# Diagonal blocks of a Gram matrix in two or three passes, and the last output store in one or two pieces

**Trace summary.** The page is one execution under the profiler, slowest core; times in us unless marked ns, Lnnn a source line. Parts: engine busy times, 40 slices in busy tenths (PEclk is TensorE's granted clock), DMA queues, the critical chain, the costliest instruction groups (busy, mean ns, idle before and its releaser), DMA issues.

```text
span 62.5 us, 1136 instructions; the slowest of 8 cores (55.6 to 62.5 us)
## 1 busy us (share of the span) xinstructions
PE 58.5 (94%) x310; PEld 53.6 (86%) x310; DVE 40.2 (64%) x89; ACT 30.7 (49%) x60; POOL 1.6 (3%) x7
## 2 busy tenths in 40 slices
PE   2999999999999999999999999999999999999910
PEld 3999999999999889999988998888888888888900
DVE  0039394999949499975999789700848644444730
ACT  3733434944789594067786934823899300000000
POOL 3100000000000032000000000000000000000000
PEclk9999999888888888888888888888888888888885
DMA  0699899987999995530000000000000044444462
GB/s 0 153 286 135 254 286 332 312 174 289 392 373 159 165 246 203 210 159 13 10 0 0 0 0 0 0 0 0 0 0 0 0 168 168 168 176 176 168 243 93
DMA packets 4614, 8.61 MB, mean 138 GB/s; under 512 B 640, under 2 KB 1024, under 8 KB 4608
## 3 DMA queue, kind: packets, MB, share of 16 engines
q1 hardware_dynamic: 4032, 7.62, 42.9%
q10 hardware_dynamic: 576, 0.92, 4.0%
HBM read 6.43 MB, written 2.10 MB: 137 GB/s over the span
## 4 chain that ended last, share of the span: by engine, by line
PE 94%; DVE 1%; issue 0%; DVEq 0%
PE bank L650 36%; PE bank L689 20%; PE bank L663 9%; PE bank L655 9%; PE bank L659 6%; PE bank L717 6%; PE bank L779 5%; PE bank L671 1%; PE bank L679 1%; DVE ZT L516 1%; PE bank L761 0%; DVEq L515 0%; DVEq L514 0%
## 5 line engine op out<-in xcount | busy, mean ns | idle before, releaser
L650 PE MATMUL bank<-Z_high,L_high 128*128 128x512 f32 (+1 forms) x36 | 11.4, 404 | 0.0
L516 DVE SCALAR_TENSOR_TENSOR ZT<-bank,scale,X 128x512 f32<-128x512 f32 (+1 forms) x9 | 6.2, 692 | 5.4 <-PE bank L650 5.3
L650 PEld LDWEIGHTS bank<-Z_high,L_high 128*128 128x128 f32 x36 | 7.6, 218 | 1.3
L655 PE MATMUL bank<-Z_high 128*128 128x390 f32 (+1 forms) x32 | 8.3, 356 | 0.0
L663 PE MATMUL bank<-Z_low,Z_high 128*128 128x384 f32 (+1 forms) x32 | 8.2, 348 | 0.0
L272 ACT CAST Z_high<-ZT 128x512 fp32r<-128x512 f32 (+1 forms) x8 | 4.8, 596 | 5.3 <-DMA ZT<-ctxT_dram 5.2
L650 PE MATMUL bank<-Z_high,L_low 128*128 128x512 f32 (+1 forms) x18 | 7.3, 404 | 0.0
L689 PE MATMUL bank<-X_high,thetaT_high 128*128 128x512 f32 x16 | 7.1, 446 | 0.0
L689 PE MATMUL bank<-X_low,thetaT_high 128*128 128x512 f32 x16 | 6.9, 433 | 0.0
L689 PE MATMUL bank<-X_high,thetaT_low 128*128 128x512 f32 x16 | 6.9, 432 | 0.0
L404 DVE TENSOR_TENSOR Z_low<-ZT,Z_high 128x512 fp32r<-128x512 f32 x8 | 5.5, 685 | 1.9 <-ACT Z_high L272 1.9
(11 more groups left out here) (84 smaller groups left out, 101.2 us busy)
## 6 DMA issues: line engine op xcount, KB each, us to landing
ZT<-ctxT_dram SPq DMA_DIRECT2D x8, 256.0 KB, 6.2
X<-x_dram SPq DMA_DIRECT2D x8, 256.0 KB, 12.4
out_dram<-ZT SPq DMA_DIRECT2D x4, 256.0 KB, 2.1
out_dram<-ZT ACTq DMA_DIRECT2D x3, 256.0 KB, 2.4
thetaT<-theta_wT_dram SPq DMA_DIRECT2D x1, 512.0 KB, 8.4
phiT<-phi_wT_dram SPq DMA_DIRECT2D x2, 256.0 KB, 9.8
gT<-g_wT_dram SPq DMA_DIRECT2D x1, 512.0 KB, 15.1
wT<-w_wT_dram SPq DMA_DIRECT2D x1, 512.0 KB, 15.5
```

Source lines behind the costliest of these rows:

```text
L516: nc.vector.scalar_tensor_tensor(out=stage[:, j, start:start + size], in0=bank[OUT_BANK[n]][:, 0:size], scalar=scale[:, j:j + 1], in1=X[:, ...
L650: last = nc.tensor.matmul(dst, stationary(s), moving(m), start=(n == 0 and q == 0), stop=(n == len(blocks) - 1 and q == len(PASSES) - 1))
L655: nc.tensor.matmul(s_bank(i), Z_high[:, n, i, 0:P], Z_high[:, n, S_BLOCKS[i], :], start=(n == 0), stop=False)
```

**Timings so far.**

| what | value |
|---|---|
| time, median of 3 runs | 64.03 us (63.93 to 64.05) |
| the profiled execution: its time, its span | 63.99 us, 62.5 us |
| PE busy (matmul) | 58.5 us, 94% of the span |
| DVE busy, ACT busy | 40.2 us, 30.7 us |
| PE's waits, all together | 1.1 us, once, ahead of the warm-up matmuls |
| chain that ended last, by engine | PE 94%, DVE 1% |
| span and granted TensorE clock of core 0 (slowest) | 62.5 us, 0.839 |
| the same of core 2 | 55.6 us, 1.000 |

**Computes.**

```python
# x, x_2 = ctx: (8, 512, 1024) float32; theta_w, phi_w, g_w: (256, 512); w_w: (512, 256)
g_x = (einsum('oc,bcn->bon', g_w, x_2) + g_b[None, :, None]).transpose(0, 2, 1)
theta_x = (einsum('oc,bcn->bon', theta_w, x) + theta_b[None, :, None]).transpose(0, 2, 1)
phi_x = einsum('oc,bcn->bon', phi_w, x_2) + phi_b[None, :, None]
W = einsum('bnc,bcm->bnm', theta_x, phi_x) / 1024
y = einsum('bnm,bmc->bnc', W, g_x).transpose(0, 2, 1)
wy = einsum('oc,bcn->bon', w_w, y) + w_b[None, :, None]
out = bn_gamma * (wy - bn_mean) * rsqrt(bn_var + 1e-5) + bn_beta + x
```

**Patch.** Rows 2 and 3 of S now get the third pass (low by high) for their diagonal block too, so `gram_low` streams 256 columns where it streamed 128 in those rows (16 matmuls), and their diagonal blocks are no longer transposed, added and scaled. Rows 0 and 1 keep two passes. The low parts are stored in six blocks per chunk where there were eight. ScalarE and VectorE run their steps in a changed order, and the first chunk is rounded as one block by ScalarE and three by VectorE, where it was two and two. The last output tile is stored as two halves of 64 partitions, one by each queue. Parts that only rename or re-index are left out.

```diff
-    OFF_BLOCKS = [slice(1, 3), slice(2, 4), slice(3, 4), slice(0, 1)]
-    KEPT_OF_ROW = [slice(0, 3), slice(3, 6), slice(6, 8), slice(8, 10)]
-    KEPT_MIRRORED = [1, 2, 4, 5, 7, 8]
-    KEPT_DIAGONAL = [0, 3, 6, 9]
-    LOW_AT = [1, 4, 3, 6]
-    LOW_OF_ROW = [slice(5, 2, -1), slice(0, 7, 3), slice(7, 5, -1), slice(1, 3)]
+    TWO_PASS_ROWS = 2
+    THIRD_PASS = [slice(1, 3), slice(2, 4), slice(2, 4), slice(0, 4, 3)]
+    THIRD_AT = [slice(1, 3), slice(1, 3), slice(0, 2), slice(0, 2)]
+    KEPT_IN_ROW = [slice(0, 3), slice(0, 3), slice(1, 2), slice(0, 1)]
+    KEPT_OF_ROW = [slice(0, 3), slice(3, 6), slice(6, 7), slice(7, 8)]
+    KEPT_MIRRORED = [1, 2, 4, 5, 6, 7]
+    KEPT_DIAGONAL = slice(0, 4, 3)
+    LOW_AT = [1, 2, 4, 5]
+    LOW_OF_ROW = [slice(0, 5, 2), slice(3, 6), slice(4, 6), slice(1, 6, 4)]
     PAIRS = [slice(0, 2), slice(2, 4), slice(4, 6)]
     PAIR_NEEDS_ROWS = [1, 2, 4]
-    DIAGONAL_PAIRS = CB // 2
     T_ORDER = [1, 2, 0, 3]
-    T_BLOCKS = {1: [0, 1, 2, 3], 2: [0, 1, 3, 2], 0: [0, 1, 2, 3], 3: [1, 2, 0, 3]}
-    S_BANK, MIRROR_BANK, DIAGONAL_BANK = [0, 1, 2, 3], [4, 5, 4], [6, 5]
+    T_BLOCKS = {1: [0, 1, 2, 3], 2: [0, 1, 2, 3], 0: [0, 1, 2, 3], 3: [1, 2, 0, 3]}
+    S_BANK, MIRROR_BANK, DIAGONAL_BANK = [0, 1, 2, 3], [4, 5, 4], 6
...
-        Z_low = sb("Z_low", [P, NB, 2 * CB, P], f32r)
+        Z_low = sb("Z_low", [P, NB, CB + TWO_PASS_ROWS, P], f32r)
...
         def low_blocks(n):
-            at = Z_low[:, n, LOW_AT[0]:LOW_AT[0] + 2 * 3, :]
-            return at.rearrange("p (b q) c -> p b q c", q=3)[:, :, 0:3:2, :]
+            return Z_low[:, n, :, :].rearrange("p (a q) c -> p a q c", q=3)[:, :, 1:3, :]
         def doubled_blocks(n):
-            at = Z_low[:, n, 5:8, :]
-            return bass.AP(tensor=at.tensor, offset=at.offset, ap=[at.ap[0], [-5 * P, 2], [2 * P, 2], [1, P]])
-        def s_off(t, i):
-            return t[:, i, OFF_BLOCKS[i], :]
-        def s_diagonal(t, g):
-            first = 2 * g * (CB + 1)
-            return t[:, :, :, :].rearrange("p a b c -> p (a b) c")[:, first:first + CB + 2:CB + 1, :]
+            return Z_low[:, n, 0:4:3, :]
+        def s_three_passes(t, i):
+            return t[:, i, THIRD_PASS[i], :]
+        def s_diagonal(t):
+            return t[:, :, :, :].rearrange("p a b c -> p (a b) c")[:, 0:CB + 2:CB + 1, :]
...
+        def store_half(queue, half):
+            j, start, size = OUT_TILES[-1]
+            at = start % BANK
+            part = slice(half * P // 2, (half + 1) * P // 2)
+            row = j * P + half * P // 2
+            queue.wait_ge(out_ready, len(OUT_TILES))
+            queue.dma_start(out[start // BANK, row:row + P // 2, at:at + size],
+                            stage[part, j, start:start + size]).then_inc(out_stored, 16)
         block = ctx.enter_context(nc.Block())
@@ -248,9 +256,10 @@
                 load_x(n)
             load_weights(W_W, w_wT)
-            for n in range(0, len(OUT_TILES), 2):
+            for n in range(0, len(OUT_TILES) - 1, 2):
                 store(sp, n)
-            sp.wait_ge(out_stored, 16 * len(OUT_TILES))
+            store_half(sp, 0)
+            sp.wait_ge(out_stored, 16 * (len(OUT_TILES) + 1))
...
-                of = slice(0, HB) if n == 0 else slice(0, CB)
+                of = slice(0, 1) if n == 0 else slice(0, CB)
...
-            for n in range(7):
+            for n in range(6):
                 round_z(n)
             root_variance()
+            round_z(6)
             round_z(7)
             round_weights(THETA_W)
             round_x(0)
-            round_x(1)
             keep_s(0)
             round_s(0)
+            round_x(1)
             round_x(2)
             keep_s(1)
             round_x(3)
-            round_s(1)
+            keep_s(2)
             round_mirror(0)
             round_phi(0)
             round_mirror(1)
-            keep_s(2)
             keep_s(3)
-            round_diagonal(0)
+            round_diagonal()
             round_phi(1)
+            round_s(1)
             round_s(2)
+            round_mirror(2)
+            round_theta(0)
             round_s(3)
-            round_mirror(2)
-            round_diagonal(1)
-            round_t(0)
             round_weights(G_W)
-            round_t(1)
             round_x(4)
-            round_t(2)
+            for n in range(3):
+                round_t(n)
             round_phi_sum()
             round_x(5)
-            round_theta(0)
+            shift_x(0)
+            shift_x(1)
+            round_t(3)
             round_x(6)
-            round_t(3)
             round_x(7)
             round_theta(1)
             read_phi_sum()
             round_weights(W_W)
+            shift_x(2)
             round_m(0)
-            shift_x(0)
             round_m(1)
-            shift_x(1)
-            shift_x(2)
+            shift_x(3)
+            shift_x(4)
             round_l(0)
             round_l(1)
-            for n in range(3, 6):
+            round_theta(2)
+            for n in range(5, 8):
                 shift_x(n)
-            round_theta(2)
             round_theta(3)
-            shift_x(6)
-            shift_x(7)
-            for n in range(1, len(OUT_TILES), 2):
+            for n in range(1, len(OUT_TILES) - 1, 2):
                 store(act, n)
+            store_half(act, 1)
...
-                nc.vector.tensor_copy(Z_high[:, 0, HB:CB, 0:P], z_blocks(0)[:, HB:CB, :]).then_inc(z_first_rounded, 1)
+                nc.vector.tensor_copy(Z_high[:, 0, 1:CB, 0:P], z_blocks(0)[:, 1:CB, :]).then_inc(z_first_rounded, 1)
...
             double_z(3)
+            scales(1)
+            scales(2)
             split_z(4)
-            scales(1)
+            scales(3)
             double_z(4)
+            scales(4)
             split_z(5)
-            scales(2)
-            scales(3)
+            scales(5)
+            double_z(5)
             split_z(6)
-            double_z(5)
+            split_z(7)
             double_z(6)
-            scales(4)
-            split_z(7)
-            scales(5)
             double_z(7)
+            scales(6)
+            scales(7)
             split_weights(THETA_W)
             split_x(0)
-            split_x(1)
+            scales(8)
+            read_zsum(0)
             split_s(0)
-            read_zsum(0)
-            split_x(2)
-            split_x(3)
+            for n in range(1, 4):
+                split_x(n)
             split_mirror(0)
-            add_diagonal(0)
+            add_diagonal()
+            split_phi(0)
             split_mirror(1)
+            split_diagonal()
+            split_phi(1)
+            split_s(1)
             read_zsum(1)
-            split_phi(0)
-            split_diagonal(0)
-            split_phi(1)
-            add_diagonal(1)
-            split_s(1)
+            split_mirror(2)
             split_s(2)
-            scales(6)
             read_zsum(2)
-            split_mirror(2)
-            split_diagonal(1)
+            scales(9)
             read_zsum(3)
+            whole_t(0)
+            sum_phi(0)
             split_s(3)
-            sum_phi(0)
-            whole_t(0)
             sum_phi(1)
-            scales(7)
             whole_t(1)
             sum_phi(2)
             whole_t(2)
-            scales(8)
             sum_phi(3)
+            scales(10)
             split_t(0)
-            split_weights(G_W)
             split_t(1)
             whole_t(3)
             split_phi_sum()
+            split_weights(G_W)
+            split_x(4)
             split_t(2)
             split_t(3)
-            scales(9)
-            for n in range(4, 7):
-                split_x(n)
+            split_x(5)
+            split_x(6)
             whole_m(0)
             split_x(7)
-            scales(10)
             split_weights(W_W)
             split_m(0)
             whole_m(1)
+            split_m(1)
             split_theta(0)
-            split_m(1)
             split_l(0)
             split_l(1)
             for n in range(1, 4):
...
             def gram_low(n, i):
-                nc.tensor.matmul(s_bank(i)[:, AT_IN_ROW[i], :], Z_low[:, n, LOW_AT[i], :],
-                                 Z_high[:, n, OFF_BLOCKS[i], :], start=False, stop=False)
+                nc.tensor.matmul(s_bank(i)[:, THIRD_AT[i], :], Z_low[:, n, LOW_AT[i], :],
+                                 Z_high[:, n, THIRD_PASS[i], :], start=False, stop=False)
             def gram_by_low(n, i):
                 mm = nc.tensor.matmul(s_bank(i)[:, :, 0:P], Z_high[:, n, i, 0:P], Z_low[:, n, LOW_OF_ROW[i], :],
@@ -671,13 +677,10 @@
                     mm = nc.tensor.transpose(mirror_bank(g)[:, q, :], S_full[:, KEPT_MIRRORED[n], :], ident[:, :])
                 mm.then_inc(mirror_filled, 1)
-            def turn_diagonal(g):
-                pe.wait_ge(s_kept, 2 * g + 2)
-                if g == 1:
-                    pe.wait_ge(mirror_split, 2)
-                for q in range(2):
```

(52 more changed lines are left out.)

**Forecast.** TensorE's instruction stream was taken to bound the kernel. From 64.03 us, 0.26 (transposes) and 0.1 (tail) came off and 0.05 was added, giving 63.7 us, with a range of 63.4 to 64.15.

**After the run.** The edit cost 0.95% of the run time.

| | before | after |
|---|---|---|
| time, median (range) of 5 runs | 64.03 us (63.87 to 64.29) | 64.67 us (64.58 to 64.74) |
| ratio of after to before | | 1.0095, 95% interval 1.006 to 1.0131 |
| span of the slowest core in the profile | 62.46 us | 63.03 us |
| its last finish ends | 60.26 us | 60.25 us |
| from there to the end of the span | 2.20 us | 2.78 us |

The kernel is slower by 0.95%, about 0.6 us. The experiments compare only runs in which no group of cores had a lower clock than the rest and whose time is within 1.5% of the fastest run of the same kernel, which leaves a single run each for the last two.

The account below looks back on a forecast made before the run.

Parts of the forecast that it names:

- the one on the tail: After the last finish: the 0.41 us issue shrinks with half the rows, latency stays; 0.1 us gained, 0 to 0.2.
- The two transposes that go: TensorE's work on S: two transposes of 0.13 us each go, which removes 0.26 us.
- The third pass over 256 columns in place of 128: Rows 2 and 3 of S, 16 matmuls: 1.1 us by columns, but counted at 0.0 to 0.1 us added.
- the weight load sets the pace: Work on S: the matmul behind the short pass takes 0.20 us instead of 0.14, its weight load being unfinished.
- The strongest way to a slower kernel: g's weight split behind T's on VectorE, or similar step, 0.6 us late: 64.3 us; slower by over 0.2%: chance 0.13.
- The first chunk's new division: Start of S: moves the start by less than 0.1 us, as warm-up matmuls run up to it.

Follow-up runs that it names:

- the last two: Kernel before with the last tile as two 64-partition halves, both by SyncE: 59.08 us; kernel before with only the first such half stored: 58.60 us.

**Why the prediction was wrong.**

The forecast was 63.7 us, faster by 0.5%; measured were 64.67 us against 64.03, slower by 0.95% (0.6 to 1.3%).

**The main cause is the halved store of the last tile.** No engine computes beside the last store, so whatever it takes after VectorE has finished the last output tile is added to the time. This tail, from the end of the last finish to the end of the span, was 2.2 us with one store of 128 partitions; with two halves of 64 partitions on two queues it was 2.65 to 2.78 us on the eight cores, +0.5 us. With only this part put into the kernel before, the time rose by 1.2% (0.7 to 1.75%), and with this part and the first chunk's division taken out of the changed kernel it stood at 0.998 of before (0.995 to 1.001).

The step of the prediction that failed is the one on the tail. It took the issue of the last store to shrink with half the rows and the rest of the latency to stay, read 0.41 us of issue, and counted 0.1 us gained. The issue before was 0.33 us; the other 0.08 are the way from VectorE's end to the issue. An issue of 64 partitions took 0.52 to 0.55 us, not less. And the halves land 2.1 (SyncE's) and 2.4 us (ScalarE's) after their issue begins, where the whole tile landed after 1.8: from the issue's end on SyncE's half needs 1.5 to 1.6 us as the whole tile did, but ScalarE's, which ends last, needs 1.8. So 0.2 us of the loss are the issue and some 0.3 us the landing. The sign of the term was wrong, and its size, 0.5 us, is more than all gains of the change together.

What in the halved store costs, by the mean tails of five kernels that differ in nothing else (cores of one kernel scatter by 0.02 to 0.4 us):

| last tile stored as | issues | tail |
|---|---|---|
| one store, 128 partitions, 128 KB | 0.33 us | 2.21 us |
| two column halves of 128 partitions, two queues | 0.33 and 0.36 us | 2.40 us |
| one half of 64 partitions alone, the other not stored | 0.53 us | 2.35 us |
| two halves of 64 partitions, two queues | 0.53 and 0.55 us | 2.79 us |
| the same two on one queue, one after the other | 0.52 us each | 2.98 us |

The shape of 64 partitions costs 0.2 us of issue even when the store is alone, and lengthens the tail by 0.14 us. Splitting in the good shape, by columns, lengthens it by 0.2 us. Both together cost 0.6 us, more than their sum. That two issues at once slow each other was the natural rival for the long issue, and it is ruled out twice: two at once in the 128-partition shape are not slow, and a single one in the 64-partition shape is. For the way from issue to landing the question stays open. SyncE's half landed after 1.99 us alone and after 2.12 beside ScalarE's; ScalarE's half, the one that ends the tail, landed after 2.42. Whether the two transfers disturb each other, or ScalarE's queue lands later by itself, no run shows, since none stored a half or the whole last tile by ScalarE alone. Nor do these runs settle why the issue takes longer for 64 partitions. The Trainium skill, "DMA: Bandwidth & Descriptors", section "Rules for kernel authors", says of two transfers to disjoint partition halves "Don't bother", since both run on the same 16 DMA engines, and to use one 128-partition transfer. The trace goes the same way, and further: here it was not useless but lost 0.5 us.

**What the prediction had right.** The two transposes that go were counted at 0.26 us, and the stretch that held them took 3.95 us in place of 4.21. The third pass over 256 columns in place of 128 was counted at 0 to 0.1 us, not at the 1.1 us of its columns, because the matmul behind the short pass had to wait for its weight load. Measured: the three passes of one row took 0.41 us before and 0.40 after. From the second chunk of S to the first matmul of T, TensorE got 0.17 us faster (medians), so all added columns together cost at most 0.1 us, and a part of that may be the clock, which fell earlier there. At the full clock they cost more: three passes took 0.345 us before and 0.36 to 0.37 after, and the same stretch got only some 0.06 us shorter. That the weight load sets the pace is the prediction's argument; no run changed the weight load by itself. The Trainium skill, "TensorE: Matmul & The Clock Gate", section "LDWEIGHTS (loading the stationary operand)", has the load of the weights grow with its columns, at 128 columns 128/1.2 = 107 ns (an estimate by its formula); the trace agrees in kind: with the short pass in place, the three matmuls took 0.115 us each in the mean at the full clock and 0.134 us at a granted 0.81, close to the 0.12 and 0.133 us without it, though they had a sixth fewer columns.

The strongest way to a slower kernel was held to be a step of ScalarE or VectorE that comes late in the new order, the split of g's weights above all. It did not happen: from the first matmul of T to the start of the last finish every core at the lower clock took 35.45 us, before and after, and TensorE did not wait in that stretch. The time did end on the slower side, but not by this way.

**A smaller miss.** The first chunk's new division (one block rounded by ScalarE and three by VectorE, in place of two and two) was held to be worth less than 0.1 us as the warm-up matmuls would cover it. They did not: in nearly every core the first matmul waited for the data, 0.66 us after the first cast before and 0.82 after. Before, the later of the two casts was ScalarE's, 0.41 us for two blocks; after, it was VectorE's, 0.55 us for three, where it had taken 0.30 for two. That is 0.16 us, in the stream ahead of the tail, and with 0.05 us of scatter it ate the gain on S: the mean start of the last finish is 59.47 us before and 59.46 after.

The sum as measured, by the medians of the stretch with the transposes: +0.16 (rounding of the first chunk) + 0.05 (first chunk's matmuls, within the scatter of the cores) - 0.17 (transposes less added columns) + 0.48 (tail) = +0.52 us; with that stretch's means, -0.22 and +0.47 us. The times differ by 0.64 us, with an interval from 0.4 to 0.84.

**What to carry to other kernels.**

The last store has nothing to hide behind, so test its shape by itself and read the stretch from the last compute instruction to the end of the span, which no busy share and no chain shows. Here it was best on all 128 partitions and whole. And before counting columns added to or taken from a matmul, look at the distance between starts: here, at a granted clock of 0.81, a matmul of 130 columns and the one behind it took as long together (0.26 us) as two of 256 to 260.

**What the runs showed that was not expected.**

- A store's issue from SyncE took 0.33 us for 128 partitions, whether 256, 128 or 64 KB, and 0.52 us for 64 partitions with 64 KB. Half the partitions made it longer by 0.19 us. The last packet came later too, by 0.27 us: by the packets in the traces, the last one of a lone half ended 1.62 to 1.65 us after its issue began, that of the whole tile, with twice the packets, after 1.35 to 1.39 us.
- The order of two semaphore waits ahead of the first matmul seems to be worth 0.1 us: it started 0.25 us after the later cast where that one was waited for first, and 0.16 us after it where it was waited for last (two blocks each on ScalarE and VectorE, both times). No run changed this order alone.
- VectorE's cast from 32-bit to 32-bit took 0.30 us for two blocks of 128 and 0.55 us for three: more than in proportion. The difference of 0.25 us for 128 more elements is what a fall to half the rate would look like: scaling 256 elements of the low parts took 0.29 us, and 512 took 0.43, so 0.14 us for 256 more and 0.15 us besides; at half that rate 384 elements would take 0.42 + 0.15 = 0.57 us (an estimate). The Trainium skill, "VectorE: DVE Perf Modes", section "What auto-detection actually checks", asks for an even or equal outermost dimension on both sides for the doubled rate; three blocks written with gaps, an outermost dimension of 3, from one run of 384 elements would fail that. No run here varied the shape of this cast alone, so that stays an argument.
- The first chunk of S took from 1.8 to 3.2 us on different cores. That scatter, and the arrival of the first data (3.6 to 4.8 us), move single cores by more than any term of this change; only means over cores, or distances inside one stretch, could be compared.
- Two cores of the kernel before ran with the full clock and were 6 us shorter than the six at a mean granted clock of 0.84; the tail, in which TensorE is idle, was 2.10 and 2.18 us on the two and 2.24 us in the mean of the six.
